# A two-layer vision tower on one core: small VectorE steps removed, softmax scores negated so that one instruction masks them and finds their minimum, and the loop written out

## What was changed

Three steps of DVE's order go: b_lsub, b_smax and b_nmax. The router's maximum is stored negated, and ACT's exponential reads the logits themselves with it as its bias. G is scaled by -1/16 in the copy that was there before, so that scores come negated; the mask is filled with +1e30 in place of -1e30; one instruction adds the mask and finds the row's minimum, which is stored by a second row of the same line; ACT's exponential has the scale -1. In the layer norm the negated mean goes, and POOL multiplies mean, 1/deviation and -1 in one instruction. The hardware loop becomes a loop of the generating program, so turns 1 and 2 are straight code and wait on constants.

```diff
-    B_ve2.2 F_q1 P_tok1 F_sc0 B_sc0 F_cum1 P_mv0.0 B_smax0 B_nmax0 P_st0.1 B_sc1 B_prec0 P_mv0.1
-    B_smax1 B_nmax1 B_sc2 B_smax2 F_v2 B_nmax2 F_sc1 B_prec1 B_pv0 P_ve0.0 B_st3.0 B_mv3.0 B_prec2
+    B_ve2.2 F_q1 P_tok1 F_sc0 B_sc0 F_cum1 P_mv0.0 P_st0.1 B_sc1 B_prec0 P_mv0.1
+    B_sc2 F_v2 F_sc1 B_prec1 B_pv0 P_ve0.0 B_st3.0 B_mv3.0 B_prec2
...
-            with eng.Fori(1, STEPS - 1) as i:
+            for i in range(1, STEPS - 1):
                 turn(i, "PFB")
...
-            nc.gpsimd.affine_select(mad, mad, pattern=[[-NTOK, 3], [-1, NTOK]], compare_op=ALU.is_ge, fill=NEG,
+            nc.gpsimd.affine_select(mad, mad, pattern=[[-NTOK, 3], [-1, NTOK]], compare_op=ALU.is_ge, fill=-NEG,
...
-                nc.gpsimd.tensor_tensor(L.nb[0:t, u:u + 1], L.nm[0:t, u:u + 1], L.rs[0:t, u:u + 1],
-                                        ALU.mult).then_inc(L.rstd_done, 1)
+                nc.gpsimd.tensor_scalar(L.nb[0:t, u:u + 1], L.mv[0:t, u, 0:1], L.rs[0:t, u:u + 1], -1.0,
+                                        ALU.mult, ALU.mult).then_inc(L.rstd_done, 1)
...
-                copy(G[:, :, :], bank[7][:, :].rearrange("p (k e) -> p k e", k=KT)).then_inc(s["g_ready"], 1)
+                nc.scalar.activation(G[:, :, :], bank[7][:, :].rearrange("p (k e) -> p k e", k=KT), ACT.Copy,
+                                     scale=-float(E) ** -0.5).then_inc(s["g_ready"], 1)
...
-                act.wait_ge(s["lsub_ready"], U * i + u + 1)
-                nc.scalar.activation(lexp[0:t, u, :], lsub[0:t, u, :], ACT.Exp,
+                act.wait_ge(s["lmax_ready"], U * i + u + 1)
+                nc.scalar.activation(lexp[0:t, u, :], logit[0:t, u, :], ACT.Exp, bias=lmax[0:t, u:u + 1],
...
-                nc.scalar.activation(prob[0:t, u, 0:t], sm[0:t, u, 0:t], ACT.Exp, bias=nmax[0:t, u:u + 1],
-                                     scale=float(E) ** -0.5, accum_out=psm[0:t, u:u + 1]
+                nc.scalar.activation(prob[0:t, u, 0:t], sm[0:t, u, 0:t], ACT.Exp, bias=nmax[0:t, u:u + 1], scale=-1.0,
+                                     accum_out=psm[0:t, u:u + 1]
...
-                    nc.vector.tensor_scalar(L.ve[0:t, u:u + 1], L.mv[0:t, u, 1:2], LN_EPS, None, ALU.add)
-                    nc.vector.tensor_scalar(L.nm[0:t, u:u + 1], L.mv[0:t, u, 0:1], -1.0, None,
-                                            ALU.mult).then_inc(L.pre_done, 1)
+                    nc.vector.tensor_scalar(L.ve[0:t, u:u + 1], L.mv[0:t, u, 1:2], LN_EPS, None,
+                                            ALU.add).then_inc(L.pre_done, 1)
...
-                nc.vector.tensor_reduce(lmax[0:t, u:u + 1], logit[0:t, u, :], AX, ALU.max
+                nc.vector.tensor_reduce(lmax[0:t, u:u + 1], logit[0:t, u, :], AX, ALU.max, negate=True
...
-                nc.vector.tensor_tensor(sm[0:t, u, 0:t], bank[FB + u][0:t, 0:t], maskadd[0:t, 0:t],
-                                        ALU.add).then_inc(s["sm_ready"], 1)
...
+                nc.vector.tensor_tensor_reduce(sm[0:t, u, 0:t], bank[FB + u][0:t, 0:t], maskadd[0:t, 0:t],
+                                               1.0, -NEG, ALU.add, ALU.min, accum_out=nmax[0:t, u:u + 1]
+                                               ).then_inc(s["nmax_ready"], 1)
```

More of the change, by code:

```diff
@@ L287, in load_x @@
                 sp.dma_start(xT[:, :, OFF[u]:OFF[u] + T[u]],
-                             a["x"][bass.ds(i * P, P), :, OFF[u]:OFF[u] + T[u]]).then_inc(x_loaded[u], 16)
+                             a["x"][i * P:(i + 1) * P, :, OFF[u]:OFF[u] + T[u]]).then_inc(x_loaded[u], 16)
             def load_w(n, dst, signal):
@@ L323, in store @@
                     sp.wait_ge(s["out_ready"], U * i + u + 1)
-                    sp.dma_start(out[bass.ds(i * STOK + OFF[u], T[u]), :],
+                    sp.dma_start(out[i * STOK + OFF[u]:i * STOK + OFF[u] + T[u], :],
                                  o_sb[0:T[u], u, :]).then_inc(out_stored[u], 16)
@@ L333, in _ @@
             fetch(1)
-            with sp.Fori(1, STEPS - 1) as i:
+            for i in range(1, STEPS - 1):
                 fetch(i + 1)
@@ L380, in _ @@
                                     base=0, channel_multiplier=1)
-            nc.gpsimd.affine_select(mad, mad, pattern=[[NTOK, 3], [0, NTOK]], compare_op=ALU.is_ge, fill=NEG,
+            nc.gpsimd.affine_select(mad, mad, pattern=[[NTOK, 3], [0, NTOK]], compare_op=ALU.is_ge, fill=-NEG,
                                     base=NTOK - 1, channel_multiplier=-1)
@@ L986, in b_lmax @@
                 dve.wait_ge(s["logit_ready"], c)
-                nc.vector.tensor_reduce(lmax[0:t, u:u + 1], logit[0:t, u, :], AX, ALU.max
+                nc.vector.tensor_reduce(lmax[0:t, u:u + 1], logit[0:t, u, :], AX, ALU.max, negate=True
                                         ).then_inc(s["lmax_ready"], 1)
-            def b_lsub(i, u):
-                t, c = T[u], U * i + u + 1
-                dve.wait_ge(s["lmax_ready"], c)
-                nc.vector.tensor_scalar(lsub[0:t, u, :], logit[0:t, u, :], lmax[0:t, u:u + 1], None,
-                                        ALU.subtract).then_inc(s["lsub_ready"], 1)
             def b_h2a(i, u):
@@ L1036, in b_sc @@
                 dve.wait_ge(s["sc_mm"], c)
-                nc.vector.tensor_tensor(sm[0:t, u, 0:t], bank[FB + u][0:t, 0:t], maskadd[0:t, 0:t],
-                                        ALU.add).then_inc(s["sm_ready"], 1)
-            def b_smax(i, u):
-                t, c = T[u], U * i + u + 1
-                dve.wait_ge(s["sm_ready"], c)
-                nc.vector.tensor_reduce(smax[0:t, u:u + 1], sm[0:t, u, 0:t], AX, ALU.max
-                                        ).then_inc(s["smax_ready"], 1)
-            def b_nmax(i, u):
-                t, c = T[u], U * i + u + 1
-                dve.wait_ge(s["smax_ready"], c)
-                nc.vector.tensor_scalar(nmax[0:t, u:u + 1], smax[0:t, u:u + 1], -float(E) ** -0.5, None,
-                                        ALU.mult).then_inc(s["nmax_ready"], 1)
+                nc.vector.tensor_tensor_reduce(sm[0:t, u, 0:t], bank[FB + u][0:t, 0:t], maskadd[0:t, 0:t],
+                                               1.0, -NEG, ALU.add, ALU.min, accum_out=nmax[0:t, u:u + 1]
+                                               ).then_inc(s["nmax_ready"], 1)
             def b_prec(i, u):
@@ L1094, in _ @@
                       "B_st3": stats(3, hB, s["h3_ready"]), "B_mv3": mean_var(3), "B_ve3": var_eps(3),
-                      "B_ffn": b_ffn, "B_lmax": b_lmax, "B_lsub": b_lsub, "B_h2a": b_h2a, "B_lrec": b_lrec,
-                      "B_gate": b_gate, "B_z": b_z, "B_lora": b_lora, "B_sc": b_sc, "B_smax": b_smax,
-                      "B_nmax": b_nmax, "B_prec": b_prec, "B_pv": b_pv, "B_xr": mix("xr_ready", xr, mur),
+                      "B_ffn": b_ffn, "B_lmax": b_lmax, "B_h2a": b_h2a, "B_lrec": b_lrec,
+                      "B_gate": b_gate, "B_z": b_z, "B_lora": b_lora, "B_sc": b_sc,
+                      "B_prec": b_prec, "B_pv": b_pv, "B_xr": mix("xr_ready", xr, mur),
                       "B_xk": mix("xk_ready", xk, muk), "B_rkv": b_rkv},
```

11 lines of the change are left out of this document (4 added, 7 removed).

## The computation

```python
def _layernorm(x, axis=-1, eps=1e-05):
    m = jnp.mean(x, axis=axis, keepdims=True)
    v = jnp.var(x, axis=axis, keepdims=True)
    return (x - m) / jnp.sqrt(v + eps)

# router of the dense layer (8 experts of rank 8)
logits = jnp.einsum('bsd,ed->bse', x, router_w) + router_b
gating = jax.nn.softmax(logits, axis=-1).astype(jnp.bfloat16)

# causal attention of the second layer
scores = jnp.einsum('bqd,bkd->bqk', Q, K) / jnp.sqrt(jnp.asarray(d, x.dtype))
scores = scores + mask
attn = jax.nn.softmax(scores, axis=-1)
return jnp.einsum('bqk,bkd->bqd', attn, V)
```

## The kernel as it stood

| | |
|---|---|
| device time, median of 3 runs | 265.37 us (263.80 to 266.16) |
| span of the profiled execution, first to last instruction | 260.7 us |
| median less span | 4.67 us |
| mean granted TensorE clock, as a share of full speed | 0.954 |
| busy: PE, DVE, POOL, ACT | 215.3, 175.8, 118.0, 115.8 us |
| DMA | 9.26 MB, a mean of 36 GB/s |

### Profiler output for the unedited kernel

The page is one execution under the profiler, slowest core; times in us unless marked ns, Lnnn a source line. Parts: engine busy times, 40 slices in busy tenths (PEclk is TensorE's granted clock), DMA queues, the critical chain, the costliest instruction groups (busy, mean ns, idle before and its releaser), DMA issues.

```text
span 260.7 us, 4852 instructions
## 1 busy us (share of the span) xinstructions
PE 215.3 (83%) x1536; PEld 163.9 (63%) x1536; DVE 175.8 (67%) x601; ACT 115.8 (44%) x356; POOL 118.0 (45%) x209
## 2 busy tenths in 40 slices
PE   0672997799999699999996999997989995768494
PEld 0561975468778376778874748685665773446283
DVE  5445297983995687975957688839579884554621
ACT  4514743224766333338665235258563422245431
POOL 4121579035649336176478262571774336030503
PEclk9997799999999799999999899999999999899779
DMA  6899230000000000024000000100000001000001
GB/s 199 223 240 271 53 80 6 0 3 5 0 1 0 3 0 3 12 53 118 0 0 0 0 0 0 34 14 1 0 0 4 0 19 30 0 0 3 1 0 45
DMA packets 16426, 9.26 MB, mean 36 GB/s; under 512 B 11068, under 2 KB 16408, under 8 KB 16408
## 3 DMA queue, kind: packets, MB, share of 16 engines
q1 hardware_dynamic: 16408, 9.03, 13.3%
HBM read 7.85 MB, written 1.18 MB: 35 GB/s over the span
## 4 chain that ended last, share of the span: by engine, by line
PE 48%; issue 16%; DVE 15%; POOL 12%; ACT 6%; DMA 2%; POOLq 1%; SPq 0%; DVEq 0%
PE bank L495 10%; PE bank L571 9%; PE bank L605 8%; POOL ln_rs L398 4%; PE bank L638 3%; DVE kcum L930 3%; PE bank L642 3%; POOL ln_nb L401 3%; PE bank L523 2%; PE bank L669 2%; PE bank L674 2%; DMA xT<-in_x_dram 2%; ACT xn_back L720 2%; PE bank L662 2%; PE bank L581 1%
## 5 line engine op out<-in xcount | busy, mean ns | idle before, releaser
L398 POOL TENSOR_TENSOR ln_rs<-ln_ve,mhalf 108x1 f32<-108x1 f32 (+1 forms) x48 | 27.1, 564 | 87.1 <-DVE ln_nm L885 86.9
L720 ACT ACTIVATE xn_back<-hB,ln_nb,ln_rs 108x256 f32<-108x256 f32 (+1 forms) x36 | 21.6, 599 | 48.3 <-POOL ln_nb L401 48.3
L571 PE MATMUL bank<-qexp,kT 128*108 128x432 f32 (+1 forms) x96 | 38.5, 524 | 1.8 <-ACT qexp L757 1.8
L495 PE MATMUL bank<-wp_hi,x_hi 128*108 128x256 f32 (+1 forms) x72 | 21.9, 304 | 10.1 <-DVE x_lo L843 8.7
L941 DVE TENSOR_TENSOR S<-bank,mask 108x432 f32<-108x432 f32 (+1 forms) x48 | 25.1, 548 | 4.0 <-PE bank L571 3.3
L571 PEld LDWEIGHTS bank<-qexp,kT 128*108 128x108 f32 (+1 forms) x96 | 14.8, 170 | 13.5 <-issue 5.4
L444 POOL TENSOR_TENSOR qexp<-qT,headmask 128x864 f32<-128x864 f32 (+1 forms) x16 | 22.5, 1415 | 1.5 <-DVE qT L908 1.5
L523 PEld LDWEIGHTS bank<-ident,xn_back 108*128 108x128 f32 (+1 forms) x72 | 9.3, 147 | 19.7 <-ACT xn_back L720 16.0
L523 PE MATMUL bank<-ident,xn_back 108*128 108x108 f32 (+1 forms) x72 | 13.1, 265 | 10.0 <-ACT xn_back L720 10.0
L495 PE MATMUL bank<-wp_lo,x_hi 128*108 128x256 f32 (+1 forms) x72 | 20.9, 291 | 0.0
L495 PE MATMUL bank<-wp_hi,x_lo 128*108 128x256 f32 (+1 forms) x72 | 20.9, 290 | 0.0
(11 more groups left out here) (145 smaller groups left out, 570.8 us busy)
## 6 DMA issues: line engine op xcount, KB each, us to landing
xT<-in_x_dram SPq DMA_DIRECT2D x8, 324.0 KB, 4.6
xT<-in_x_dram SPq DMA_DIRECT2D x4, 216.0 KB, 4.9
out_dram<-o_sb SPq DMA_DIRECT2D x8, 108.0 KB
S<-in_L_tok_W_proj_dram SPq DMA_DIRECT2D x2, 384.0 KB, 3.7
out_dram<-o_sb SPq DMA_DIRECT2D x4, 72.0 KB
wcat<-in_L_ffn_cat_dram SPq DMA_DIRECT2D x1, 272.0 KB, 5.9
S<-in_L_attn_Wk_dram SPq DMA_DIRECT2D x1, 256.0 KB, 3.8
S<-in_L_attn_Wv_dram SPq DMA_DIRECT2D x1, 256.0 KB, 4.1
```

The source lines that it names most:

```text
L398: nc.gpsimd.tensor_tensor(L.rs[0:t, u:u + 1], L.ve[0:t, u:u + 1], mhalf[0:t, :], ALU.pow).then_inc(L.rstd_done, 1)
L495: ins = nc.tensor.matmul(out_ap, lhs, rhs, start=(n == 0), stop=(n == len(terms) - 1))
L571: nc.tensor.matmul(bank[S_BANK[j % 2]][0:T[u], 0:4 * T[u]].rearrange("p (h t) -> p h t", h=4), kT[:, ft, OFF[u]:OFF[u] + T[u]], qexp[:, ft ...
L720: nc.scalar.activation(L.xn[0:t, u, :], h[0:t, u, :], ACT.Identity, bias=L.nb[0:t, u:u + 1], scale=L.rs[0:t, u:u + 1]).then_inc(L.xn_done, 1)
```

## Forecast, written ahead of the run

Waits between TensorE and VectorE were taken to bound the kernel. Terms 6.6 + 0.75 + 0.3 + 0.6 + 0.7 = 8.95 us off the 260.7 us span gave 251.7, plus 4.67 around it 256.4 us; range 253.5 to 260.8 us.

## Measured

Change in run time: -4.6%.

| | before | after |
|---|---|---|
| device time, median of 4 runs each | 264.59 us (263.48 to 266.16) | 252.57 us (251.40 to 255.15) |
| span of the profiled execution | 260.7 us | 249.7 us |

The ratio is 0.954, with a 95% interval of 0.946 to 0.962: the change makes the kernel 12.0 us faster.

A forecast was written before the change was run, and what follows sets the result against it.

The forecast's parts named there:

- (7): Hardware loop written out as straight code in turns 1 and 2: gain 0, bounds 0 and 0.6 us.
- the base: Start and end around the profiled span, taken as 4.67 us that the change leaves alone.
- (1): Softmax in turns 1 and 2, mask and minimum ahead of the scan: 3.3 us a turn, 6.6 us in all.
- the small waits that I expected ahead of the second and third transposes: Sign in the changed kernel's loop turns: a small TensorE wait should now stand ahead of the second and third transposes.
- the scan gets away sooner: Rival for turns 1 and 2: tiles 1 and 2 no longer wait, 0.95 us more a turn, 254.5 us; chance 0.14.
- (2): Softmax in turn 3: exponential comes 0.9 us forward, of which 0.75 us count; bounds 0.3 and 0.9.
- (3): Softmax in turn 4: two rows in place of three bring the third exponential 0.3 us forward; bounds 0 and 0.6.
- (4): Router's subtraction taken out: 0.2 us in each loop turn and 0.2 us in turn 3; bounds 0 and 1.4.
- (5): Minus-mean on VectorE taken out of the norms: 0.07 us at about ten places, 0.7 us.
- (6): GpSimd's product in the norms becomes a tensor_scalar: same cost, 0; bounds -1 and +3.6 us.
- the sign that it would stay near 0.19 us: Sign in the changed kernel: GpSimd's L398, the norm's product, should keep a median near 0.19 us.
- the rival's 1.5 us: Rival of a slow GpSimd tensor_scalar in every norm: at 1.5 us it takes 4.2 us more, 269.5 us; chance 0.04.

The follow-up runs named there:

- e1: Kernel before with VectorE's maximum and scaling of tile 0 put ahead of the scan, nothing else: 258.67 us, 0.986 of before.
- e8: Kernel before with maximum and scaling of tile 0 ahead of the scan and the loop written out: 258.32 us, 0.980 of before.
- e4: Kernel before with all of the change but the combined instruction (mask, maximum and scaling stay three instructions): 255.83 us, 0.982 of before.
- e9: Kernel before, loop written out on one engine alone: turns 1 and 2 take 54.48 and 55.15 us (VectorE), 54.39 and 54.41 us (GpSimd).
- e5: Changed kernel with the scan put back ahead of tile 0's combined instruction, waiting for the first score product: 257.44 us, 0.981 of before.
- e10: Changed kernel with the scan of feature tile 1 moved up, before GpSimd's qexp products begin: 253.54 us, 0.964 of before.

## Afterwards

### Why the prediction was wrong, point by point

The rungs from before to after, taken in this order, in us a turn by the periods of turns 1 and 2: order 2.9 (before to e1), loop 0.8 (e1 to e8), small steps 0.28 and 0.14 (e8 to e4), combined instruction 0.84 and 0.90 (e4 to after). Together 4.8 and 4.7.

**The step that failed.** "(7) The loop is written out. [...] So I take 0, bounds 0 and 0.6." The loop was worth 0.79 us in each of turns 1 and 2 on top of the order (e1 to e8), 1.6 us over both; written out on GpSimd alone, in the kernel before, 0.77 and 0.72 us (e9, one run). I had looked for the time of a jump. What came instead is another order behind the second qexp: in straight code on GpSimd the scan goes first and ends 0.61 to 0.65 us behind qexp, in a pass of GpSimd's loop the first qk goes first and the scan ends 1.36 or 1.37 us behind qexp (before, e1, turn 2 of e9 on VectorE's side). Turn 1 of that last kernel is the exception, with 0.68 us, and why the loop has this effect stays open. My evidence, that turns 1 and 2 agree to 0.03 us, could not have shown it: both are passes of the same loop. The trace of before did show it, in GpSimd's rows of loop turn 2 and of turn 3, which is straight code:

```profile
139.39 0.78 POOL L453 TENSOR_TENSOR qk<-qT,kcum 128x288 f32<-128x288 f32 x1
140.93 0.79 POOL L453 TENSOR_TENSOR qk<-qT,kcum 128x288 f32<-128x288 f32 x1 [0.76 <-DVE kcum L930]
...
188.14 2.73 POOL L444 TENSOR_TENSOR qexp<-qT,headmask 128x864 f32<-128x864 f32 x2
190.84 2.02 POOL L453 TENSOR_TENSOR qk<-qT,kcum 128x288 f32<-128x288 f32 x2
```

In turn 2 the scan ends at 140.79, 0.62 us behind the first qk; in turn 3 at 191.51, 0.64 us behind qexp and ahead of both qk. I read the 1.52 us of turn 3 as another load on GpSimd. The Trainium skill (Runtime: NRT & Kernel Launch, Instruction fetch mechanics) has it that kernels are better unrolled, the rule that I had set aside. Unrolling did pay here, but no run shows a fetch as the cause.

As large in the number, though no matter of the kernel, is the base: 1.8 us (below).

**(1) Softmax in the loop turns, 3.3 us forecast.** The mechanism held: wait and low clock are gone, and e5 brings back the wait in both turns and the low clock in one. The sentence "Now the scan is what is late: it starts at 137.65, ends as before near 140.9" was wrong by that 0.7 us. P_tok2 starts 4.5 to 4.7 us sooner in its turn, not 3.3, and the small waits that I expected ahead of the second and third transposes are not there. The steps behind it were too long as well: the storing row takes 0.08 us, not 0.15, and from the scan's end to the exponential of tile 2 every tile saves. Order and combined instruction give 3.7 to 3.8 us a turn, and with the loop P_tok2 falls to where TensorE has no wait left, the same place as without any scan (e10). So for TensorE it came out as the rival "the scan gets away sooner", which I had given 0.14 and argued away by the same 0.03 us; ScalarE still waits 1.13 us for tile 1. The rival's 254.5 us is near what my sum would have given with the span as it turned out (256.4 - 2.05 = 254.35), and 1.9 us above the result by the same base.

**(2) Softmax in turn 3, 0.75 us.** The 0.55 us wait is gone and the turn is 1.04 us shorter, about the 0.75 us and the norm's and the router's share together; no run takes them apart in this turn. A fall of the clock near the end of turn 3 is left in the changed kernel (0.97 over the turn, as before). The turn of e4, whose clock stays at 1.00, takes 45.75 us, 1.1 us less than the changed kernel's with two steps more a tile: 1.1 us is an estimate of what is still to be had there.

**(3) Turn 4, 0.3 us.** Too large: the wait for the third exponential goes from 0.39 us to 0.25, the turn from 37.31 to 37.22.

**(4), (5) Router and minus-mean, 1.3 us over all.** In turns 1 and 2 the mask comes 0.45 us sooner (e8 to e4), but P_tok2 only 0.12 us, as the scan's end hangs on GpSimd. Over both turns 0.42 us by the periods, where I had some 0.6; turn 4 shows next to none.

**(6) GpSimd's tensor_scalar, 0.** Its median is 267 ns against 189 for the product, so 0.08 us each; the sign that it would stay near 0.19 us failed. It is far from the rival's 1.5 us; no run separates it from the steps that it came with.

**The base.** I took 4.67 us around the span, from a median and one span. Each run's record gives device time and span together: 1.9 to 2.2 us apart in the kernel before, 1.7 in the changed kernel. The profiled execution of before was thus a run of about 262.7 us under a median of 264.6 to 265.4, and that of after a 251.40 us run under 252.57. Of the 3.8 us between forecast and result, the span makes 2.0 (11.0 saved, 8.95 forecast) and the base 1.8 (4.67 against 252.57 - 249.7).
